# Sparse attention layer: the overflow rows processed as the last of 17 positions, with all regular tiles stored by plain transfers

**Trace summary.** The page is one execution under the profiler, slowest core; times in us unless marked ns, Lnnn a source line. Parts: engine busy times, 40 slices in busy tenths (PEclk is TensorE's granted clock), DMA queues, the critical chain, the costliest instruction groups (busy, mean ns, idle before and its releaser), DMA issues.

```text
span 309.4 us, 4878 instructions
## 1 busy us (share of the span) xinstructions
PE 255.9 (83%) x1616; PEld 221.1 (71%) x1616; DVE 233.8 (76%) x346; ACT 145.0 (47%) x435; POOL 198.3 (64%) x155
## 2 busy tenths in 40 slices
PE   2999999503289999999999999996899549999880
PEld 1444578403189999988989999995699439999770
DVE  0796747099999999999998999779959399772111
ACT  1054345330736856856736636632464123664540
POOL 6570006788788788888887888888878888400111
PEclk9999999555759999999999999999799959999996
DMA  7999987988897574434445343472451323200000
GB/s 250 327 402 399 403 322 231 371 304 281 248 335 215 174 243 121 133 112 125 122 133 125 108 133 82 120 251 67 145 161 33 97 65 95 74 1 19 15 21 17
DMA packets 31433, 53.24 MB, mean 172 GB/s; under 512 B 6953, under 2 KB 12589, under 8 KB 31291
## 3 DMA queue, kind: packets, MB, share of 16 engines
q1 hardware_dynamic: 18104, 28.06, 27.1%
q0 software_dynamic: 10576, 20.11, 22.4%
q10 hardware_dynamic: 2726, 4.73, 4.1%
HBM read 61.49 MB, written 6.42 MB: 220 GB/s over the span
## 4 chain that ended last, share of the span: by engine, by line
POOL 38%; issue 27%; PE 14%; DMA 9%; DVE 4%; SPq 4%; POOLq 1%; ACT 0%; DVEq 0%
POOL gath L443 31%; POOL adj_ring L443 7%; PE psum L606 5%; PE psum L619 5%; DMA kv_table<-stage 4%; DMA adj_ring<-in_adj_dram 4%; PE psum L588 2%; SPq L338 2%; DMA adj_ring<-kv_table,long_ids 1%; DVE stage L989 1%; POOLq L443 1%; POOL long_x L443 1%; PE psum L596 1%; DVE pv L1107 1%; DVE prod L1056 1%
## 5 line engine op out<-in xcount | busy, mean ns | idle before, releaser
L443 POOL DMA_INDIRECT gath<-kv_table,idx x112 | 154.6, 1381 | 59.7 <-issue 59.7
L619 PE MATMUL psum<-w,hid 128*128 128x257 f32 x272 | 67.3, 401 | 12.6 <-ACT hid L813 12.6
L606 PE MATMUL psum<-h_t,w 128*128 128x128 f32 x544 | 67.6, 277 | 0.9 <-ACT h_t L878 0.9
L606 PEld LDWEIGHTS psum<-h_t,w 128*128 128x128 f32 x544 | 65.5, 193 | 2.1 <-ACT h_t L878 1.1
L619 PEld LDWEIGHTS psum<-w,hid 128*128 128x128 f32 x272 | 52.2, 198 | 20.6 <-ACT hid L813 13.4
L588 PE MATMUL psum<-eye,pv 128*128 128x128 f32 x288 | 38.2, 291 | 18.7 <-DVE pv L1107 18.7
L588 PEld LDWEIGHTS psum<-eye,pv 128*128 128x128 f32 x288 | 35.1, 154 | 19.1 <-DVE pv L1107 16.6
L784 ACT ACTIVATE squares<-adj_ring,minus_half 128x2048 f16<-128x2048 int32 x16 | 32.0, 1998 | 29.2 <-DVE stage L989 19.1
L1063 DVE TENSOR_REDUCE sc<-prod 128x64 f32<-128x2048 f32 x18 | 41.0, 2278 | 0.1
L1056 DVE TENSOR_TENSOR prod<-gath,q 128x2048 f32<-128x2048 f32 x16 | 36.6, 2286 | 4.4 <-DMA gath<-kv_table,idx 4.4
L813 ACT ACTIVATE hid<-psum,b_fold 128x128 f32<-128x128 f32 x136 | 38.5, 366 | 3.0 <-PE psum L606 1.9
(11 more groups left out here) (133 smaller groups left out, 297.5 us busy)
## 6 DMA issues: line engine op xcount, KB each, us to landing
adj_ring<-in_adj_dram SPq DMA_DIRECT2D x64, 256.0 KB, 8.0
kv_table<-stage ACTq DMA_DIRECT2D x16, 256.0 KB, 5.6
gath<-kv_table SPq DMA_DIRECT2D x16, 256.0 KB, 3.1
w<-in_w_dram SPq DMA_DIRECT2D x2, 1024.0 KB, 12.0
gath<-kv_table,idx POOLq DMA_INDIRECT x112, 3.6
out_dram<-outs SPq DMA_DIRECT2D x14, 128.0 KB, 3.0
xt<-in_x_t_dram SPq DMA_DIRECT2D x3, 512.0 KB, 9.6
wkvq<-in_w_kvq_dram SPq DMA_DIRECT2D x1, 512.0 KB, 4.5
```

The lines of the kernel that those rows point to most:

```text
L443: pool.indirect_dma_start(dst, None, table, bass.IndirectOffsetOnAxis(ap=ids, axis=0), bounds_check=N - 1, oob_is_err=False).then_inc(done ...
L606: last = mm(bank[FF1_BANK + f // HALF_FB][:, bass.ts(f % HALF_FB, P)], w1[:, k, bass.ts(f, P)], h1_t[:, k], start=f % HALF_FB == 0 and k = ...
L619: last = mm(dst, hid[:, f], w2[:, f], start=False, stop=f == FB - 1, skip_group_check=True)
```

**Starting point.**

| | us |
|---|---|
| median of 3 runs | 311.46 (311.14 to 313.79) |
| the profiled execution's own time | 311.37 |
| its span | 309.4 |
| busy: TensorE (PE) | 255.9 |
| busy: VectorE (DVE) | 233.8 |
| busy: GpSimd (POOL) | 198.3 |
| busy: ScalarE (ACT) | 145.0 |

**Reference program.**

```python
mask = adj.astype(float32) + eye(n)
q, k, v = (h @ W.T + b for each of Wq, Wk, Wv)        # n x 8 heads x 32
scores = where(mask == 0, -1e9, q . k / sqrt(32))
attn_out = (softmax(scores) @ v) @ Wo.T + bo
h1 = layer_norm(h + attn_out, ln1_g, ln1_b)
h2 = layer_norm(h1 + relu(h1 @ W1.T + b1) @ W2.T + b2, ln2_g, ln2_b)
```

**Modification.**

`LONG`, the position of the long rows, goes from 14 to 16. Tile 14 and tile 15 take positions 14 and 15. All steps placed relative to `LONG` (the gather of the long rows' own data, the extra scan, the gathers of the two halves, the turning of their x, the check flag) move two positions later. Before, tiles 14 and 15 were written by GpSimd's indirect DMA with the long rows' indices put out of bounds; now every tile is stored by SyncE's plain DMA, and one scatter of the long rows is issued once all 16 stores have landed. The index tile for the two replaced scatters is gone.

```diff
-LONG = 14
+LONG = 16
@@
-        plain_ids = sb("plain_ids", [P, ITEMS - 1 - LONG], I32)
@@
             def scatter(p):
                 wait_alone(pool, out_ready, p + 1)
-                if p == LONG:
-                    for r in range(OUT_RING):
-                        wait_alone(pool, stored[r], 16 * stores_of(r, LONG))
-                    ids, rows = long_ids[:, SLOTS:SLOTS + 1], long_out[:]
-                else:
-                    wait_alone(pool, long_stored, 16 * (p - LONG))
-                    ids, rows = plain_ids[:, p - LONG - 1:p - LONG], outs[:, p % OUT_RING]
-                pool.indirect_dma_start(out, bass.IndirectOffsetOnAxis(ap=ids, axis=0), rows, None,
+                for r in range(OUT_RING):
+                    wait_alone(pool, stored[r], 16 * stores_of(r, LONG))
+                pool.indirect_dma_start(out, bass.IndirectOffsetOnAxis(ap=long_ids[:, SLOTS:SLOTS + 1], axis=0), long_out[:], None,
                                         bounds_check=N - 1, oob_is_err=False).then_inc(long_stored, 16)
@@
-                if j > LONG + 3:
-                    scatter(j - 4)
@@ mark_long
-                v.scalar_tensor_tensor(out=plain_ids[:], in0=marks[:, LONG:T], scalar=float(N), in1=own_no[:, LONG:T],
-                                       op0=ALU.mult, op1=ALU.add).then_inc(long_step, 1)
@@ mark_places
-                dve.wait_ge(long_step, 8)
+                dve.wait_ge(long_step, 7)
@@ scan_long
-                wait_alone(dve, long_step, 9)
+                wait_alone(dve, long_step, 8)
```

**After the run.** New time over old: 1.0058, so slower.

| | before | after |
|---|---|---|
| median, us | 311.69 (310.69 to 314.37, 20 runs) | 313.65 (312.10 to 316.01, 20 runs) |
| ratio to before | | 1.0058, 95% interval 1.0037 to 1.0079 |
| profiled execution's own time, us | 311.37 | 313.71 |
| its span, us | 309.4 | 312.0 |
| start of GpSimd's last scatter to the end of the span, us | 5.29 | 4.05 |

Slightly slower, by 0.58%: about 1.8 us. The spans differ by 2.6 us.

The account below looks back on a forecast made before the run. GpSimd's back-to-back gathers were taken to set the pace where the change acts. Tail start 0.1, longer sum 1.9 and extra waits 0.2 made 2.2 us more: 313.7 us, range 311.2 to 316.6.

Parts of the forecast that it names:

- this term at 1.88 us: In the last position's slot sum: 32 summing matmuls instead of 16 would add 1.88 us (3.69 - 1.81).
- The gathers find no new wait: GpSimd's gathers, unchanged in number, stay 0.30 us apart without new waits; the last starts again near 266.07 us.
- The tail now hangs on the last gather: At the end, TensorE waits for the long rows' last gather, landing at 269.4 us, instead of working off its backlog.
- From the last gather's landing to the sum 11.74 us: Second product, scores, softmax and two weightings of the long rows take 11.74 us, all now exposed.
- The start of the tail hardly moves: The last position's first slot sum starts at 281.2 us against 281.11 before, counted as 0.1 us more.
- Two more waits ahead of the scatter cost 0.2 us: At the very end, two more semaphore waits before the scatter add an estimated 0.2 us.
- The two scatters removed are off the path: Removing two scatters and storing tiles 14 and 15 plainly was taken as off the path, with no term in the sum.
- The way to a slower end, a low clock in the sum: If TensorE's granted clock is not back at 1.00, the 3.69 us sum doubles and the time is 317.4 us.

**Why the prediction was right, and where two of its steps missed.**

The prediction was 313.7 us, no change by the 1% bound, with the slower side the likelier one; measured were 313.65 us, 0.58% slower. Part of that closeness is luck: the prediction missed two terms of opposite sign, +1.7 us in the start of the tail and -1.24 us in the kernel's last drain, and they nearly cancel.

**Main cause.** The item of the long rows has its slots summed by 32 matmuls, every tile by 16. As the last item, its own sum stands between the last weighted values and the end, so the 16 more are paid in full. In the two chains of waits the sum took 3.66 us after the change and 1.81 us before: 1.85 us, against a measured loss of about 1.8 us. With half of this sum left out the changed kernel took 311.69 us, 0.9979 times the kernel before (0.9947 to 1.0011): no loss left. With the long rows one position earlier, at 15 of 0 to 16, the ratio was 1.0005 (0.9980 to 1.0031). The prediction had this term at 1.88 us.

That 1.85 and 1.8 us agree so closely is no proof by itself, since the other differences between the two profiles add up to +0.75 us. The proof is in the two runs. What they leave open is how much the granted clock adds: where it was low during the sum, the sum cost another 1.7 us, and the unprofiled executions don't show how often it was.

**The gathers find no new wait: right.** GpSimd issues its gathers 0.30 us behind one another in both orders, to the last one.

**The tail now hangs on the last gather: right.** With four of the last gathers left out, the changed kernel's last sum began at 277.71 us and not at 282.92, and the time fell to 311.22 us (ratio 0.9956, 0.9933 to 0.9978), though the sum then met the low clock. The same edit to the last gathers of the kernel before changed nothing (ratio 1.0001, 0.9969 to 1.0034): there the last gathers are done long before TensorE, which needs 24.1 us of its own work from the long rows' sum to the last position's.

**From the last gather's landing to the sum 11.74 us: right**, 11.88 us.

**"The start of the tail hardly moves" (+0.1 us): missed by 1.7 us between the two profiles.** The last gather started 1.54 us later (267.61 for 266.07 us). The traces show where that comes from: the first gather started 0.15 us later (47.62 for 47.47 us), and the 129 gathers ahead of the last one together took 51.7 us more than 1.00 us each, before the change 50.3 us. That excess is gathers stretched beside VectorE's work (last section), and it differs from execution to execution: with the long rows last, 50.6 us and a last gather at 266.40 us, 51.7 and 267.61, 52.5 and 268.14, 52.4 and 268.24. With the long rows at position 15 the last gather started at 265.31 us, and the kernel before with four gathers left out had its last sum start 1.73 us later than its full form. So this is no clear effect of the change. The prediction took single profiled times as exact to 0.1 us where executions of one order lie over 1 us apart.

**Two more waits ahead of the scatter cost 0.2 us: right**, 0.25 us (1.71 for 1.46 us from VectorE's last operation).

**"The two scatters removed are off the path": missed by 1.24 us in the other direction.** The two transfers are off the path, but the kernel ends with GpSimd's drain, and that took 2.86 us for 4.12. The prediction stopped at the scatter's start and took everything behind it as equal. An extra scatter shortly before the last one isn't enough to lengthen the drain: with tile 15 written by a scatter again, 6 us ahead of the last one, the drain took 2.91 us. From the last scatter's start to the end the five profiled kernels that end with the long rows' scatter took 3.9 to 4.1 us, the three that end with a tile's 4.7 to 5.3 us. The last scatter itself landed 2.4 us after its issue in all eight, so the difference lies behind its landing. Why is open.

**The way to a slower end, a low clock in the sum: real, but not in the profile of the changed kernel.** There the granted clock fell to 0.50 near 276 us, while TensorE had been idle since 270.8, and was back at 1.00 at about 282.8 us, with TensorE at work again since 277.62 and the sum starting at 282.92. In three variants with the long rows last (four gathers left out, matmuls added in TensorE's wait, tile 15 written by a scatter) it was low in the sum, which took 5.35, 5.35 and 5.45 us for 3.69. The sum didn't double, as the prediction had it for this case, because the clock was at 1.00 again before the sum ended. "TensorE: Matmul & The Clock Gate" of the Trainium skill, section "What's actually happening", ties the clock to how busy the engine has been recently, 1.2 GHz when idle and 2.4 when busy; the stretches agree in that 0.50 came after a wait and 1.00 after work, but neither at once: TensorE worked from 277.62 to 282.8 us at 0.50.

**A trap in the chain of waits.** It names eight matmuls at the low clock, 3.80 us, just ahead of the sum. With constant matmuls put into TensorE's wait before them, the clock stayed at 1.00 and the eight took 2.00 us, but the sum began at 283.27 us, no earlier: VectorE's weighted values came only then. TensorE had waited 2.48 us for them, the clock fell about 0.4 us into the sum, and the sum took 5.35 us. The time was 314.86 us, ratio 1.0063 (1.0026 to 1.0100), no gain.

**What to carry to other kernels.**

Put an item with more work than the others where another item's work stands behind it: one position from the end was free here to within 0.3%, and in the last position the 16 more matmuls were paid in full. Before adding up a tail from one profile, look at how far executions of the same order lie apart (here over 1 us in the start of the tail), and include what comes behind the last transfer: the last engine's drain here is worth 3 to 4 us.

Keeping TensorE busy in a wait helps only if there is no wait left between that work and the matmuls on the path.

**What the runs showed of the hardware beyond that.**

GpSimd's gathers take 1.00 us, but 1.9 to 3.1 us where they start during one of VectorE's tensor_tensor operations on 128x2048 f32 (2.29 us, both inputs in SBUF). Timelines of the changed kernel, GpSimd and VectorE:

```profile
246.07 2.71 POOL L442 DMA_INDIRECT adj_ring<-kv_table,long_ids  x1 [0.30 <-issue]
249.08 2.29 POOL L442 DMA_INDIRECT adj_ring<-kv_table,long_ids  x1 [0.30 <-issue]
251.68 1.00 POOL L442 DMA_INDIRECT adj_ring<-kv_table,long_ids  x1 [0.30 <-issue]
```

```profile
245.61 2.29 DVE L1099 TENSOR_TENSOR pv<-gath,wts 128x2048 f32<-128x2048 f32 x1
248.22 2.29 DVE L1048 TENSOR_TENSOR prod<-gath,q 128x2048 f32<-128x2048 f32 x1
...
251.06 2.27 DVE L1055 TENSOR_REDUCE sc<-prod 128x64 f32<-128x2048 f32 x1
```

The gather at 251.68 us lies beside a tensor_reduce and isn't stretched. Of the changed kernel's 130 gathers 35 took over 1.5 us, together 50.8 us more than 1.00 us each. The end of a stretched gather is tied to VectorE: all 35 end 0.86 to 0.89 us behind the end of the VectorE operation that was running when they started (34 times a tensor_tensor, once a scalar_tensor_tensor, all over 2048 columns). Above, 246.07 + 2.71 = 248.78 us is 0.88 us behind 245.61 + 2.29 = 247.90 us. A gather that was already under way when the tensor_tensor started kept its 1.00 us, in all 14 such cases. "SBUF — State Buffer" of the Trainium skill, section "Who interferes with whom", has tensor_tensor with both inputs in SBUF contend with GpSimd's reads, and infers that descriptor generation isn't held up by it. The first agrees with these rows. The inference doesn't fit them, and the measurement decides: the whole gather is held, and the next one with it, since the two above start 3.01 us apart, two plain ones 1.30. The rows don't show which part of the gather is held. No run here took VectorE's operations away, so the cause is read from the matching ends in the traces and not from an experiment.
